# Later slots for the output path, and another order within the slots, in one attention stage of an eight-stage kernel

## The chip, the cores and the metric

The kernel runs on one core of a Trainium2 chip. Its time is the device time of one execution in microseconds (us); the medians are over several executions. Five engines take part: TensorE (PE in the profile, its weight loads PEld), VectorE (DVE), ScalarE (ACT), GpSimd (POOL) and SyncE (SP), which here only issues DMAs. Each engine works off its own list of instructions; they meet at semaphores.

## The reference

The program computes eight residual blocks on x of 8 batches, 256 tokens and 256 channels, in float32:

```python
x = x + L0_attn_a(layernorm(x))    # 16 heads, softmax over tokens
x = x + L0_ffn(layernorm(x))
x = x + L0_attn_b(layernorm(x))
x = x + L0_ffn(layernorm(x))
x = x + L1_attn_a(layernorm(x))    # retention
x = x + L1_ffn(layernorm(x))       # gate, fwht, 1024 wide
x = x + L1_attn_b(layernorm(x))    # the stage that is changed
x = x + L1_ffn(layernorm(x))
```

The changed stage is L1_attn_b. Its attention runs, for every token, over that token's 32 half heads, not over tokens:

```python
q = split(x @ Wq.T) * 8 ** -0.5         # (b, n, 32, 8)
k = split(x @ Wk.T)
v = (x @ Wv.T).reshape(b, n, 16, 16).transpose(0, 2, 1, 3)
att = softmax(nan_to_num(einsum('bnqd,bnkd->bnqk', q, k)))
diff = att[:, :, :16, :16] - lam * att[:, :, 16:, 16:]
out = einsum('bnah,bhnd->bnad', diff, v)
out = out * rsqrt(mean(out * out, -1, keepdims=True) + 1e-5) * (1 - LAM_INIT)
out = out.reshape(b, n, 256) @ Wo.T + bo
```

## The kernel before

All weights and x stay in the on-chip memory. The order of work on every engine is written out by hand. `together` runs a counter n of slots and, within one n, calls the slot functions of four stages one after the other: retention (slots from 0), the first ffn1 (from 64), the token attention (from 128, called B1 here) and the second ffn1 (from 190). A stage sees its own slot g = n - START. `due(g, offset)` gives batch b when g = 8 b + offset, so that a batch comes every 8 slots and an offset tells in which slot of that batch's life a step is placed. Two steps whose offsets agree modulo 8 fall into one slot, and stand there in the order of the lines. A slot has no duration: it only sets the order of the instructions in each engine's list.

In B1 a batch passes these steps, all in `tokens` (and `at_slot`) of each engine:

- `stats` (L1475), `rstd_of` (GpSimd, L778 and L780), `normalise` (L1486), `x_turned` (TensorE, helper at L2261), then the high and low halves of the turned x; `q_out`, `k_out`, `v_out` (helper at L386), their high halves on ScalarE (L1059) and low halves on VectorE (L1491).
- Stores of Q, K and V to DRAM on SyncE (L608, L626) and loads in another layout: `load_q` (L620, eight issues on SyncE, and four on ScalarE, L1089), `load_k` (ScalarE, L1102 and L1104), `load_v` (L632, eight).
- `scores(b,h)` for h = 0 and 1 (L2062, 32 matmuls each), for half of the token groups each; `less_maximum(b,h)` on VectorE (clamp L1502, maximum L1504, difference L1506); `probs(b,h)`, exp on ScalarE (L1068); `weights_of(b,h)` on VectorE (sum L1510, reciprocal L1512, L1514, product L1519, which writes the tile V).
- `turned` (L2075), `attend(b,h)` (L2089), `heads_out` on ScalarE (L1078), `store_out` (ScalarE, L1110) to DRAM, `load_out` back (SyncE, L640).
- The output path: `clipped` (GpSimd, L829), `squares` (ScalarE, L1094), `square_sums` (VectorE, L1525), `token_heads` (GpSimd, L811 to L821, five operations that wait for one another), `a_turned` (TensorE, L2261), high and low halves of aT, `y_out`, `residual` (L1530).

Waits that matter: `scores(b+1,0)` waits for the loads of Q and K; `load_q(b+1)` waits for both halves of `scores(b)`; `turned(b,h)` waits for `weights_of(b,h)`; `x_turned(b)` waits for `normalise(b)`; `squares(b)` waits for the clip, `square_sums(b)` for the squares, `token_heads(b)` for the sums, `a_turned(b)` for the last operation of `token_heads(b)`; `load_out(b)` waits for `token_heads(b-1)`. On TensorE the transposes `x_turned(b+2)` stand directly ahead of `scores(b,0)`.

In the second ffn1 `up` (24 matmuls) stands in its even slots, `down` (12 matmuls) in its odd ones; the gate on ScalarE (L1180), the product on VectorE (L1674) and the halves (L1188, L1678) lie between them. Its first `up` stands in slot 62 of B1 and waits for `x_low` (L1668).

Of the kernel before, what the change touches and what calls it, by code (L numbers as in the profile page):

```python
# [36 lines left out]
TT = S // P  # L37
# [111 lines left out]
def build(nc, T, out):  # L149
    ctx = ExitStack()  # L150
    with ctx:
# [250 lines left out]
        def due(g, offset):  # L402

            b, r = divmod(g - offset, ROUNDS)
            return [b] if r == 0 and 0 <= b < B else []
# [84 lines left out]
        def _(sp):  # L490
# [25 lines left out]
            for s, st in enumerate(STAGES):  # L516
# [83 lines left out]
                if st.kind == "tokens":  # L600
                    def tokens(s):
# [39 lines left out]
                                             o_groups[b % 2, o_row[i]:o_row[i] + 16].rearrange("a (g d) -> g a d", d=16)).then_inc(sig.sem["oload"], 16)  # L641

                        def at_slot(g):
                            for b in due(g, 9):
                                load_out(b)
                            for b in due(g, -7):
                                load_q(b)
                            for b in due(g, 2):
                                load_v(b)
                            for b in due(g, -13):  # L650
                                store(b, "ql", "qstore", "qload", 16 * 3 * GROUP, QT, q_groups)
                            for b in due(g, -12):
                                store(b, "kl", "kstore", "kload", 32, KT, k_groups)
                            for b in due(g, -11):
                                store_v(b)
                        return at_slot
# [19 lines left out]
        def _(pool):  # L676
# [95 lines left out]
            def stage(s, st):  # L772
# [72 lines left out]
                            prepare([A0_JOBS[g]])  # L845

                def tokens_at(g):
                    for b in due(g, -19):
                        rstd_of(b)
                    for b in due(g, 11):  # L850
                        clipped(b)
                    for b in due(g, 13):
                        token_heads(b)
                    for b in due(g, -13):
                        row_bias(b)

                if st.kind == "narrow":
                    return narrow_at
# [63 lines left out]
        def _(act):  # L922
# [125 lines left out]
            def tokens(s, st):  # L1048
# [26 lines left out]
                def heads_out(b, h):  # L1075
                    wait("pv", b, h + 1)
                    wait("ostore", b - 1, 16)
                    act.activation(b1_O[:, 512 * h:512 * h + 512], OT[h][:], ACT.Copy).then_inc(sig.sem["outT"], 1)  # L1078
# [33 lines left out]
                def at_slot(g):  # L1112
                    for b in due(g, 8):
                        turned(b)
                    for h in range(TT):
                        for b in due(g, 9):
                            heads_out(b, h)
                    for b in due(g, 1):
                        probs(b, 0)
                    for b in due(g, 9):  # L1120
                        store_out(b)
                    for b in due(g, -7):
                        load_k(b)
                    for b in due(g, -7):
                        load_q(b)
                    for b in due(g, -16):
                        high(b, x_pair(s, b), pa, "xT", "vp", 1, "xh")
                    for b in due(g, 18):
                        high(b, aT, OT[1], "aT", "y", 1, "ah")
                    for b in due(g, -14):  # L1130
                        high(b, QT, pb, "qp", "qstore", 64, "qh")
                    for b in due(g, -13):
                        high(b, KT, pa, "kp", "kstore", 64, "kh")
                    for b in due(g, 3):
                        probs(b, 1)
                    for b in due(g, -12):
                        v_out(b)
                    for b in due(g, 12):
                        squares(b)
                return at_slot  # L1140

            def ffn0(s):
# [134 lines left out]
        def _(dve):  # L1277
# [189 lines left out]
            def tokens(s, st):  # L1467
# [64 lines left out]
                def at_slot(g):  # L1532
                    for b in due(g, 24):
                        residual(b)
                    for b in due(g, -16):
                        low(b, x_pair(s, b), pa, "xh", "xl")
                    for b in due(g, 1):
                        less_maximum(b, 0)
                    for b in due(g, 2):
                        weights_of(b, 0)  # L1540
                        less_maximum(b, 1)
                    for b in due(g, 18):
                        low(b, aT, OT[1], "ah", "al")
                    for b in due(g, -14):
                        low(b, QT, pb, "qh", "ql")
                    for b in due(g, 13):
                        square_sums(b)
                    for b in due(g, -13):
                        low(b, KT, pa, "kh", "kl")
                    for b in due(g, 4):  # L1550
                        weights_of(b, 1)
                    for b in due(g, -20):
                        stats(b)
                    for b in due(g, -17):
                        normalise(b)
# [276 lines left out]
        def _(pe):  # L1832
# [191 lines left out]
            def tokens(s, st, turn, channels_out, tokens_out, w):  # L2024
# [80 lines left out]
                def at_slot(g):  # L2105
# [10 lines left out]
                    for h in range(TT):  # L2116
                        for b in due(g, h):
                            scores(b, h)
                    for b in due(g, 18):
                        a_turned(b)  # L2120
                    for b in due(g, -14):
                        q_out(b)
                    for b in due(g, -13):
                        k_out(b)
                    for b in due(g, -12):
                        v_out(b)
                return at_slot

            def ffn0(s, turn, tokens_out):
# [334 lines left out]
```

## Time and profile before

| what | value |
|---|---|
| median of 3 runs | 1247.21 us (1240.93 to 1248.68) |
| the profiled execution | 1247.21 us, its span 1245.4 us |
| mean granted clock of TensorE | 0.863 of full speed |
| TensorE matmuls, busy | 1027.8 us, 83% |
| VectorE, busy | 701.1 us, 56% |
| ScalarE, busy | 387.6 us, 31% |
| GpSimd, busy | 319.1 us, 26% |

The span is the time between the first and the last instruction of the profiled execution. The chain of waits starts at the last instruction and goes back at each step to what released it. In the timeline a row has its start, its duration, the engine, the line and the operation; in square brackets stands how long the engine was idle before it and for what. Rows of SPq and ACTq are the issues of DMAs, not the transfers.

### The profile page before, as it was taken

How to read it: one execution, taken by the hardware profiler on the slowest of the kernel's cores; microseconds unless marked ns; L12 is line 12 of the kernel's file. 1: busy time of each engine (PE TensorE's matmuls, PEld its weight loads, DVE VectorE, ACT ScalarE, POOL GpSimd, SP SyncE). 2: the span in 40 equal slices, each digit the busy share in tenths (PEclk: the TensorE clock that was granted, in tenths of full speed). 3: DMA queues.
4: the chain of work that ended last, by engine and by line, in shares of the span. 5: the costliest groups of instructions: out<-in, count | busy, mean ns of one | idle time of the engine just before them, and what ended most of it. 6: DMA issues, size and time to landing. Idle time of an engine off the chain costs nothing.

```text
span 1245.4 us, 21464 instructions
## 1 busy us (share of the span) xinstructions
PE 1027.8 (83%) x8114; PEld 913.4 (73%) x8114; DVE 701.1 (56%) x1410; ACT 387.6 (31%) x711; POOL 319.1 (26%) x356
## 2 busy tenths in 40 slices
PE   3689988657888875678877999998898887799998
PEld 3567655446777774655656999998888887799998
DVE  4478865435445545787775544545566555544443
ACT  2146544413334221134333332332222221233232
POOL 4111301125553582411211022110233333240000
PEclk9689987869999996888896999996677675599999
DMA  7635430000011000075440000143666666210000
GB/s 235 209 121 168 123 106 3 1 1 17 18 34 51 2 1 1 27 202 170 151 130 1 2 1 1 31 105 60 137 116 127 128 125 127 39 35 9 18 19 18
DMA packets 147431, 89.39 MB, mean 72 GB/s; under 512 B 109632, under 2 KB 136256, under 8 KB 146560
## 3 DMA queue, kind: packets, MB, share of 16 engines
q1 hardware_dynamic: 142960, 70.45, 23.4%
q10 hardware_dynamic: 2944, 12.59, 3.5%
q0 software_dynamic: 1424, 4.98, 1.4%
q8 instruction: 65, 1.06, 0.4%
q14 instruction: 38, 0.31, 0.1%
HBM read 54.16 MB, written 33.55 MB: 70 GB/s over the span
## 4 chain that ended last, share of the span: by engine, by line
PE 60%; DVE 21%; issue 6%; SPq 4%; ACT 4%; DMA 3%; POOL 1%; DVEq 0%; POOLq 0%; ACTq 0%
PE SC L386 22%; PE SC L2062 8%; PE OT L386 6%; PE pb L386 6%; PE pa L386 3%; PE OT L1926 3%; DVE mx L1353 3%; PE SC L1881 2%; PE OT L2089 2%; DMA b_Q<-q_groups 2%; PE SC L1910 2%; PE pa L2261 2%; DVE ON L1611 1%; PE OT L2360 1%; SPq L620 1%
## 5 line engine op out<-in xcount | busy, mean ns | idle before, releaser
L386 PE MATMUL SC<-xT_h,w_h 128*128 128x256 f32 x512 | 148.2, 290 | 10.3 <-DVE xT_l L1668 8.0
L386 PE MATMUL SC<-xT_l,w_h 128*128 128x256 f32 x512 | 146.3, 286 | 0.0
L386 PE MATMUL SC<-xT_h,w_l 128*128 128x256 f32 x512 | 145.6, 284 | 0.0
L386 PEld LDWEIGHTS SC<-xT_h,w_h 128*128 128x128 f32 x512 | 98.3, 192 | 13.7 <-DVE xT_l L1668 11.8
L386 PE MATMUL OT<-w,Qs 128*128 128x256 f32 x768 | 104.3, 285 | 2.3 <-DVE Qs L1678 1.4
L1353 DVE TENSOR_REDUCE mx<-SC 128x4 f32<-128x1024 f32 x64 | 78.1, 1221 | 45.2 <-PE SC L1881 44.9
L386 PEld LDWEIGHTS SC<-xT_h,w_l 128*128 128x128 f32 x512 | 98.7, 193 | 0.0
L386 PEld LDWEIGHTS OT<-w,Qs 128*128 128x128 f32 x768 | 96.5, 191 | 2.9 <-DVE Qs L1678 1.6
L386 PEld LDWEIGHTS SC<-xT_l,w_h 128*128 128x128 f32 x512 | 98.2, 192 | 0.0
L1674 DVE TENSOR_TENSOR hidden_f<-SC,silu_gate 128x512 f32<-128x512 f32 x64 | 44.1, 689 | 76.4 <-ACT silu_gate L1180 76.4
L778 POOL TENSOR_SCALAR ve<-mv 128x2 f32<-128x2 f32 x32 | 7.1, 221 | 271.4 <-DVE mv L1308 116.0
L1678 DVE TENSOR_TENSOR Qs<-hidden_f,Qs 128x512 fp32r<-128x512 f32 x64 | 44.3, 693 | 44.7 <-ACT Qs L1188 44.7
L1180 ACT ACTIVATE silu_gate<-SC 128x512 f32<-128x512 f32 x64 | 38.2, 596 | 99.5 <-PE SC L386 99.0
L2062 PEld LDWEIGHTS SC<-Ks,b_Q 96*128 96x128 f32 x256 | 56.1, 310 | 5.1 <-DMA b_Q<-q_groups 4.1
L2062 PE MATMUL SC<-Ks,b_Q 96*128 96x32 f32 x256 | 56.7, 375 | 3.6 <-DMA b_Q<-q_groups 3.6
L2062 PEld LDWEIGHTS SC<-b_K,b_Q 96*128 96x128 f32 x256 | 56.1, 310 | 4.1 <-DMA b_Q<-q_groups 3.0
L2062 PE MATMUL SC<-b_K,b_Q 96*128 96x32 f32 x256 | 56.9, 375 | 2.6 <-DMA b_Q<-q_groups 2.6
L2261 PE MATMUL pa<-ident,xn 128*128 128x128 f32 x160 | 28.8, 309 | 36.6 <-DVE xn L1329 22.4
L1502 DVE TENSOR_SCALAR pr<-SC 128x1024 f32<-128x1024 f32 x16 | 19.6, 1225 | 69.8 <-PE SC L2062 69.8
L1188 ACT ACTIVATE Qs<-hidden_f 128x512 fp32r<-128x512 f32 x64 | 40.4, 632 | 50.6 <-DVE hidden_f L1674 49.8
L2261 PEld LDWEIGHTS pa<-ident,xn 128*128 128x128 f32 x160 | 20.4, 157 | 40.1 <-issue 18.7
L979 ACT ACTIVATE a_pr<-SC 128x1024 f32<-128x1024 f32 x32 | 32.8, 1025 | 43.9 <-PE SC L1910 43.9
(414 smaller groups left out, 2820.3 us busy)
## 6 DMA issues: line engine op xcount, KB each, us to landing
Qs<-q_stack SPq DMA_DIRECT2D x56, 128.0 KB, 2.9
k_stack<-KT_h SPq DMA_DIRECT2D x16, 256.0 KB, 2.6
k_stack<-KT_l SPq DMA_DIRECT2D x16, 256.0 KB, 3.1
q_stack<-QT_h SPq DMA_DIRECT2D x16, 256.0 KB, 2.3
q_stack<-QT_l SPq DMA_DIRECT2D x16, 256.0 KB, 3.2
b_Q<-q_groups SPq DMA_DIRECT2D x64, 64.0 KB
o_groups<-b_O ACTq DMA_DIRECT2D x8, 512.0 KB, 3.0
Qs<-q_stack SPq DMA_DIRECT2D x56, 64.0 KB, 3.0
```

The costliest lines, as they stand in the source:

```text
L386: ins = pe.matmul(out_ap, left[a], right[b], start=first and n == 0, stop=last and n == len(terms) - 1, **more)
L979: act.activation(pr[(b * ROUNDS + r) % len(pr)][:], SC[1][:], ACT.Exp, scale=st.scale).then_inc(sig.sem["probs"], 1)
L1180: act.activation(silu_gate[:], SC[r % 2][:, 0:512], ACT.Silu).then_inc(sig.sem["g_silu"], 1)
L1188: act.activation(joined(hid[r % 2][0][:]), hidden_f[:], ACT.Copy).then_inc(sig.sem["g_hh"], 1)
L1353: dve.tensor_reduce(mx[:, t, m0:m0 + 16].rearrange("p (u g) -> p u g", u=2)[:, :, 2 * k:2 * k + 2], SC[0][:].rearrange("p (u g k) -> p u g ...
L1674: dve.tensor_tensor(hidden_f[:], SC[r % 2][:, 512:1024], silu_gate[:], ALU.mult).then_inc(sig.sem["g_hid"], 1)
L1678: dve.tensor_tensor(joined(hid[r % 2][1][:]), hidden_f[:], joined(hid[r % 2][0][:]).bitcast(F32), ALU.subtract)\
L1881: ins = pe.matmul(SC[0][:, 512 * u + S * (g % 2):512 * u + S * (g % 2) + S], Qr[b % len(Qr)][rows, g, t * P:(t + 1) * P], Kr[b % len(Kr)][ ...
L1910: ins = pe.matmul(to[:, c + t0:c + S], Kr[b % len(Kr)][rows, r, kt * P:(kt + 1) * P], Qr[b % len(Qr)][rows, r, t0:S], start=True, stop=True)
L1926: ins = pe.matmul(OT[0][32 * n:32 * n + 32, t0:S], Vr[b % len(Vr)][:, kt, 2 * r + u, :], p[:, u, kt, t0:S], start=kt == 0, stop=kt == 1, t ...
L2062: ins = pe.matmul(SC[h][:, 32 * n:32 * n + 32], b1_rows(Qg, g), b1_rows(Kg, g), start=True, stop=True)
L2261: ins = pe.transpose(ps[:, c * S + t * P:c * S + t * P + P], src[:, t, c * P:c * P + P], ident[:])
```

## The change

In B1 alone offsets and the order within slots are changed; no operation is added or removed.

- `load_out`: offset 9 to 13; on SyncE it now stands behind `load_q`, `load_v` and the stores of Q and K, ahead of the store of V.
- `clipped` 11 to 16, `token_heads` 13 to 17 (GpSimd), `squares` 12 to 17 (ScalarE), `square_sums` 13 to 17 (VectorE), `a_turned` and the halves of aT 18 to 20.
- `weights_of(b,0)` 2 to 3, `weights_of(b,1)` stays at 4. On VectorE slot 2 held `weights_of(b,0)`, `less_maximum(b,1)`, low(aT), low(Q); it now holds `less_maximum(b,1)` and low(Q). Slot 3 now holds low(K) and `weights_of(b,0)`, slot 4 low(aT), `weights_of(b,1)` and `stats`.
- On ScalarE `probs(b,0)` now stands behind `store_out(b-1)`, `squares(b-2)` and `load_k(b+1)`; on GpSimd `rstd_of` is the last of its function.

```diff
--- before.py
+++ after.py
@@ -641,8 +641,6 @@
                                              o_groups[b % 2, o_row[i]:o_row[i] + 16].rearrange("a (g d) -> g a d", d=16)).then_inc(sig.sem["oload"], 16)
 
                         def at_slot(g):
-                            for b in due(g, 9):
-                                load_out(b)
                             for b in due(g, -7):
                                 load_q(b)
                             for b in due(g, 2):
@@ -651,6 +649,8 @@
                                 store(b, "ql", "qstore", "qload", 16 * 3 * GROUP, QT, q_groups)
                             for b in due(g, -12):
                                 store(b, "kl", "kstore", "kload", 32, KT, k_groups)
+                            for b in due(g, 13):
+                                load_out(b)
                             for b in due(g, -11):
                                 store_v(b)
                         return at_slot
@@ -845,14 +845,14 @@
                             prepare([A0_JOBS[g]])
 
                 def tokens_at(g):
-                    for b in due(g, -19):
-                        rstd_of(b)
-                    for b in due(g, 11):
+                    for b in due(g, 16):
                         clipped(b)
-                    for b in due(g, 13):
+                    for b in due(g, 17):
                         token_heads(b)
                     for b in due(g, -13):
                         row_bias(b)
+                    for b in due(g, -19):
+                        rstd_of(b)
 
                 if st.kind == "narrow":
                     return narrow_at
@@ -1115,18 +1115,18 @@
                     for h in range(TT):
                         for b in due(g, 9):
                             heads_out(b, h)
+                    for b in due(g, 9):
+                        store_out(b)
+                    for b in due(g, 17):
+                        squares(b)
+                    for b in due(g, -7):
+                        load_k(b)
                     for b in due(g, 1):
                         probs(b, 0)
-                    for b in due(g, 9):
-                        store_out(b)
-                    for b in due(g, -7):
-                        load_k(b)
                     for b in due(g, -7):
                         load_q(b)
                     for b in due(g, -16):
                         high(b, x_pair(s, b), pa, "xT", "vp", 1, "xh")
-                    for b in due(g, 18):
-                        high(b, aT, OT[1], "aT", "y", 1, "ah")
                     for b in due(g, -14):
                         high(b, QT, pb, "qp", "qstore", 64, "qh")
                     for b in due(g, -13):
@@ -1135,8 +1135,8 @@
                         probs(b, 1)
                     for b in due(g, -12):
                         v_out(b)
-                    for b in due(g, 12):
-                        squares(b)
+                    for b in due(g, 20):
+                        high(b, aT, OT[1], "aT", "y", 1, "ah")
                 return at_slot
 
             def ffn0(s):
@@ -1534,21 +1534,20 @@
                         residual(b)
                     for b in due(g, -16):
                         low(b, x_pair(s, b), pa, "xh", "xl")
-                    for b in due(g, 1):
-                        less_maximum(b, 0)
-                    for b in due(g, 2):
-                        weights_of(b, 0)
-                        less_maximum(b, 1)
-                    for b in due(g, 18):
-                        low(b, aT, OT[1], "ah", "al")
+                    for b in due(g, 17):
+                        square_sums(b)
+                    for h in range(TT):
+                        for b in due(g, 1 + h):
+                            less_maximum(b, h)
                     for b in due(g, -14):
                         low(b, QT, pb, "qh", "ql")
-                    for b in due(g, 13):
-                        square_sums(b)
+                    for b in due(g, 20):
+                        low(b, aT, OT[1], "ah", "al")
                     for b in due(g, -13):
                         low(b, KT, pa, "kh", "kl")
-                    for b in due(g, 4):
-                        weights_of(b, 1)
+                    for h in range(TT):
+                        for b in due(g, 3 + h):
+                            weights_of(b, h)
                     for b in due(g, -20):
                         stats(b)
                     for b in due(g, -17):
@@ -2116,14 +2115,14 @@
                     for h in range(TT):
                         for b in due(g, h):
                             scores(b, h)
-                    for b in due(g, 18):
-                        a_turned(b)
                     for b in due(g, -14):
                         q_out(b)
                     for b in due(g, -13):
                         k_out(b)
                     for b in due(g, -12):
                         v_out(b)
+                    for b in due(g, 20):
+                        a_turned(b)
                 return at_slot
 
             def ffn0(s, turn, tokens_out):
```

## Rows read from the trace of the kernel before

**Rows 1.** The page: busy time, share of the span and instructions of TensorE.

```profile
PE 1027.8 (83%) x8114; PEld 913.4 (73%) x8114; DVE 701.1 (56%) x1410; ACT 387.6 (31%) x711; POOL 319.1 (26%) x356
```

**Rows 2.** Chain of waits, b = 1: start, duration, engine, tile, line, count.

```profile
887.90 2.75 PE pb L386 x12
...
894.04 1.23 DVE r L1510
...
896.65 0.69 DVE V L1519
...
901.66 6.73 PE SC L2062 x32
```

**Rows 3.** Chain of waits: rows of scores for other batches.

```profile
849.74 6.73 PE SC L2062 x32
...
870.55 6.73 PE SC L2062 x32
...
911.95 7.05 PE SC L2062 x32
...
932.82 6.94 PE SC L2062 x32
...
964.40 7.12 PE SC L2062 x32
...
975.09 7.05 PE SC L2062 x32
...
996.50 6.85 PE SC L2062 x32
...
1028.10 7.12 PE SC L2062 x32
```

**Rows 4.** Timeline, VectorE: KT_l (b = 1), `less_maximum(3,1)`, clamp (b = 5).

```profile
893.09 0.69 DVE L1491 TENSOR_TENSOR KT_l<-pa,KT_h 128x512 fp32r<-128x512 f32 x1 [0.82 <-ACT KT_h L1059]
...
950.09 1.23 DVE L1502 TENSOR_SCALAR pr<-SC 128x1024 f32<-128x1024 f32 x1 [2.11 <-PE SC L2062]
...
952.60 1.22 DVE L1506 TENSOR_TENSOR pr<-pr,m 128x1024 f32<-128x1024 f32 x1
...
1014.01 1.22 DVE L1502 TENSOR_SCALAR pr<-SC 128x1024 f32<-128x1024 f32 x1 [2.11 <-PE SC L2062]
```

**Rows 5.** Timeline, issues of SyncE for b = 3.

```profile
946.95 4.02 SPq L640 DMA_DIRECT2D ON<-o_groups  x4
951.15 5.55 SPq L620 DMA_DIRECT2D b_Q<-q_groups  x8
956.89 7.72 SPq L632 DMA_DIRECT2D scratch<-v_tokens  x8
```

**Rows 6.** Timeline of GpSimd: first and last operation of `token_heads(5)`.

```profile
1054.68 0.30 POOL L811 TENSOR_SCALAR ssqe<-ssq 128x32 f32<-128x32 f32 x1 [6.45 <-DVE ssq L1525]
...
1061.86 1.06 POOL L821 TENSOR_TENSOR ON<-ON,hr 128x512 f32<-128x512 f32 x1 [0.27 <-POOL hr L817]
```

**Rows 7.** Chain of waits from T(7) into the second ffn1.

```profile
1076.31 1.24 DVE pr L1502
...
1085.47 0.61 DVE xT_l L1668
1086.12 4.54 PE SC L386 x24
...
1093.82 2.92 PE SC L386 x24
1096.74 1.93 PE OT L2089 x64
```

**Rows 8.** Timeline: `square_sums(6)` and the issue of `store_out(7)`.

```profile
1084.79 0.69 DVE L1525 TENSOR_REDUCE ssq<-sq 128x32 f32<-128x512 f32 x1
...
1099.32 0.34 ACTq L1110 DMA_DIRECT2D o_groups<-b_O  x1
```

**Rows 9.** Groups of ScalarE by line: the squares.

```profile
L1094 ACT ACTIVATE sq<-ON 128x512 f32<-128x512 f32 x8 | 5.0, 622 | 1.4 <-POOL ON L829 1.4
```

## The prediction

> **What bounds the kernel now.** The head of the page comes first: the tensor engine is busy for 83% of the span [rows 1]. That is an average over eight stages, and the diff touches one of them, the token attention (slots from 128 on, about 840 to 1120 us). So I went to the chain of waits in that stretch. Three moments carry the argument, for each batch b: S(b), when the first half of the scores of b starts (L2062); T(b), when the second half ends; and the way from T(b) to S(b+1). From S to T nothing waits: S(3) = 932.82 to T(3) = 950.09 are 17.3 us [rows 3, 4], two halves of 7.05 and between them the products with V. The stage can lose or gain time between T(b) and S(b+1), and there the chain leaves the tensor engine. For b = 1 it runs T = 887.90, the projections of Q and K, exp, then on VectorE `weights_of(1,1)` (L1510 to L1519, done 897.34), `stats(4)`, on GpSimd the `rstd` of batch 4, `normalise(4)`, on TensorE the transposes of batch 4, and S(2) = 901.66 [rows 2]. The tensor engine is through with its other work by then and waits for `xn`.
>
> The same distance for the other batches [rows 3, 4]: T(0) = 849.74 + 6.73 = 856.47, so 14.1 to S(1); T(2) = 911.95 + 7.05 = 919.00, 13.8 to S(3); T(3) = 950.09, where the clamp on VectorE starts, 14.3 to S(4); T(4) = 975.09 + 7.05 = 982.14, 14.4 to S(5); T(5) = 1014.01, 14.1 to S(6). For b = 3 and 5 the last thing waited for is the load of Q, and the SyncE rows show why it is late: `load_out` starts its four issues at 946.95, and Q's eight start at 951.15, 1.1 us after T(3) [rows 5]. That is the one wait here that the diff plainly shortens.
>
> **Part by part.** *SyncE.* `load_out` goes from ahead of `load_q` to behind `load_q`, `load_v` and the four stores. Q's issues can start at T: at most 1.1 us earlier for b = 3, and similar for b = 5. It is a gain only where Q is last; below it is not.
>
> *VectorE, the large term.* Before, `weights_of(b,0)` stood ahead of `less_maximum(b,1)`, that is ahead of T(b), in time in which VectorE then sat idle for 2.11 us waiting for the scores [rows 4]. Now it is behind. A queue is worked off in order, so all of it moves into the stretch after T, between KT_l and `weights_of(b,1)`; `low(aT)` comes between the two halves. Its length is that of `weights_of(1,1)`: 894.04 to 897.34, 3.3 us [rows 2]. `low` is 0.69 [rows 4]. KT_l ends at 893.78 for b = 1, T + 5.9 [rows 4]; in that batch no transposes of `a_turned` stand ahead of Q's projection, as will be so for all batches afterwards, so I take 5.9 for all. Then, for b of 2 and up, `weights_of(b,1)` ends at T + 5.9 + 3.3 + 0.7 + 3.3 = T + 13.2, and for b below 2, where there is no `low(aT)`, at T + 12.5. From there to S(b+1) it is the way of b = 1: 897.34 to 901.66, 4.3 us [rows 2]. New distances: 16.8 for b = 0 and 1, 17.5 for b = 2 to 4. Less the old ones (14.1, 13.8, 13.8, 14.3, 14.4): +2.7, +3.0, +3.7, +3.2, +3.1, together +15.7. For b = 5 there is no batch 8 to normalise; `turned(5,1)` waits for `part` at T + 13.2 and needs about 1 us (an estimate: eight matmuls, where 24 larger ones take 2.92 [rows 7]), so S(6) comes near T + 14.5: +0.4. For b = 6 there is no KT_l: `less_maximum` 3.7 (950.09 to 953.82 [rows 4]), 3.3, 0.7 and 3.3 end at T + 11; Q's load, with 5.6 us of issues and 7.7 from the last of them to S(4) [rows 3, 5], comes at T + 13.4 and hides that: 0.
>
> The Trainium skill (TensorE: Matmul & The Clock Gate, Architectural detail, on queue depths) says that VectorE's and ScalarE's queues are strictly first in, first out, and that only weight loads on TensorE are pulled forward. By it `weights_of(b,0)` cannot pass the waiting `less_maximum(b,1)`, though its exp is ready. The trace agrees as far as it goes: before the clamp of b = 3 VectorE stood idle for 2.11 us with later work in its list [rows 4]. If it could pass, these terms would be about 0.
>
> *After T(7).* Here the second ffn1 waits: T(7) = 1076.31, `low` of its first batch at 1085.47, its first matmul at 1086.12 [rows 7]. Now VectorE has 3.7 of `less_maximum`, 3.3, 0.7, 3.3 and 0.7 for that `low`, with no gap for exp and no `square_sums`: 1076.31 + 11.7 = 1088.0, against 1086.1: +1.9.
>
> *The output path (clip, squares, head norms, a_turned, y).* `clipped` 11 to 16, `squares` 12 to 17, `square_sums` and `token_heads` 13 to 17, but `a_turned` only 18 to 20. So 5 slots between the head norm and its reader become 3. On GpSimd `token_heads` lasts from 1054.68 to 1062.92, 8.2 us [rows 6]. Inside the stage that is covered. Before T(b) lie the second half (7.05), so `attend(b-1)` ends at T - 7.0; the copy behind it takes 0.65 and the store's issue 0.34 (1098.67 to 1099.32, and 0.34 [rows 7, 8]). The squares of b-2 come then (0.62 [rows 9]), end at T - 5.4, `square_sums` (0.69 [rows 8]) at T - 4.7, and `less_maximum(b,0)` at T - 1.0, still ahead of the clamp of the second half. The head norm is ready 8.2 after the sums, at T + 3.6, while `a_turned` now stands behind Q, K and V, past the K copy at T + 5. It costs nothing there; without that cover each microsecond of lateness would count once per batch.
>
> Under the second ffn1 it is not covered. Slots 65 and 68 are its slots 3 and 6. `attend(7)` takes 1.93 from 1096.74 and ends at 1098.67 [rows 7]; the store of the outputs is issued at 1099.32 for 0.34 [rows 8]; only behind it now do the squares of batch 6 (0.62 [rows 9]) and `square_sums` (0.69 [rows 8]) run, then 8.2 on GpSimd [rows 6]: 1109.3 with 0.1 for each handing over. TensorE meanwhile has one `down` (12 matmuls, 1.5), one `up` (24 matmuls, 2.9, as at 1093.82 [rows 7]), four transposes (0.4, an estimate from 0.12 for one matmul) and one `down`: 6.3, from 1099.3 to 1105.6, and then stands before `a_turned(6)` for 3.7 us. This stage has no other idle time to take it up: it is a loss. The array then restarts slow: 24 such matmuls after a wait took 4.54 instead of 2.92 [rows 7], +1.6. For batch 7 the squares come behind the gate, product and copies of an `up` (three steps of 0.7 each, an estimate from the 0.62 to 0.69 of such tiles [rows 8, 9]); with them, two residuals, the sums and 8.2 the norm is ready 13.5 after that `up`. TensorE has two `up`, three `down`, a `y_out` and transposes in between, 12.1: +1.4. `load_out(7)` waits for the head norm of batch 6, but its clip is still ready before ScalarE comes to the squares.
>
> The Trainium skill (same page, Part 1) says that TensorE's clock falls from 2.4 to 1.2 GHz when it idles and rises after sustained work. The two rows above, 4.54 and 2.92, agree; by them the long wait costs 1.6 more than its own length.
>
> *Moves at nothing.* `a_turned` behind `v_out`: the same four transposes, in time in which TensorE waits for VectorE; uncovered they would cost up to 1 us a batch (estimated from 0.12 to 0.2 for a matmul at either clock [rows 7]). `load_k` ahead of exp(b,0): two issues, each like the 0.34 of the store's or Q's 0.7 [rows 5, 8], hidden in front of T. `rstd_of` behind the head norm on GpSimd: needed near T + 14, while GpSimd is free from T + 4.
>
> Sum: 15.7 + 0.4 + 1.9 + 3.7 + 1.6 + 1.4 = 24.7 us. The profiled execution's own time is 1247.2 (span 1245.4 and 1.8 around it), which is also the median. 1247.2 + 24.7 = 1272.
>
> **Rivals.** *Only VectorE's order counts* (the head norms are ready under the ffn): 15.7 + 0.4 + 1.9 = 18.0, 1265. For it: I placed the squares of batch 6 by the order of ScalarE's queue, and the wait is one of few. *The output path is late inside the stage too*: `load_out` now stands behind eight loads, which end at 964.61 or T + 14.5 [rows 5], and four pairs of stores, at Q's 0.7 an issue about T + 20, and its own four issues end at T + 24, S(b+1) + 6.6. The squares want it clipped at S + 11.3, so it has about 4 us to land. Q's load took 7.7 to land (956.70 to 964.40 [rows 3, 5]). If this one takes as long, it is 3.6 late, 1.0 of that is free before T, and five batches (2 to 6) lose 2.6 each: +13, 1285. Against it: four transfers, where Q's are twelve in two queues. *Not slower*: the load of Q is what binds in truth and VectorE's part lies beside it. The deciding point is a `weights_of(b,1)` that ends by T + 10; then only the queue of SyncE counts, 1.1 us for b = 3 and 5 and up to 0.4 (half of four slow transposes) in five batches: -4, 1243. Against it: the chain of b = 1 [rows 2] has no load in it. *The change doesn't do what it says* in SyncE's part: Q's load becomes early and nobody waits for it; that is already in my forecast.
>
> **Numbers.** Forecast (both VectorE's order and the stall under the ffn) 0.60, 1266 to 1280, from VectorE's sum shortened or lengthened by 10% and the stall between 3 and 9; order alone 0.18; the late output path 0.11, 1280 to 1290; not slower, or only by a fraction of the terms, 0.11. The range from 1260 to 1284 leaves out the last and half of the third. A difference of 1% is about what a measurement of this kernel can tell from none: slower by over 1% 0.89, within 1% 0.08, faster 0.03.
>
> **What would show it.** In the profile after: the chain between T(b) and S(b+1) goes through L1510 twice and then L1475, L780, L1486; the distance is about 17 us for b = 0 to 4, and no wait for b_Q is in it. VectorE's idle time before the clamp of the second half shrinks or goes. Under the second ffn1 TensorE waits some 4 us for L821 before `a_turned`. If `weights_of(b,0)` still ended before T, or S(b+1) still waited for b_Q, the forecast would be wrong in its main term; if there is no wait for L821, in the second.

## The result, and the profile after

| | before | changed |
|---|---|---|
| median | 1246.99 us (4 runs, 1240.93 to 1248.68) | 1278.20 us (4 runs, 1276.56 to 1279.03) |
| ratio, 95% interval | | 1.0257 [1.0222, 1.0294] |
| profiled execution (span) | 1247.21 (1245.4) | 1270.25 (1268.4) |
| mean granted clock | 0.863 | 0.853 |

The changed kernel is slower by 31 us in the medians and by 23 in the profiled executions.

**The way from T(1) to S(2).** The chain of waits of the changed kernel, in the same columns as [rows 2]:

```profile
887.92 2.75 PE pb L386 x12
...
894.15 1.14 DVE r L1510
...
896.67 0.69 DVE V L1519
897.39 1.23 DVE r L1510
...
900.00 0.69 DVE V L1519
900.72 0.77 DVE bst L1475 x2
...
902.35 0.72 POOL rstd L780
...
905.00 6.73 PE SC L2061 x32
```

T(1) is 887.92, nearly the same moment as before. Then `weights_of` appears twice, once for each half (894.15 to 897.36, 897.39 to 900.69), where [rows 2] had it once, and S(2) comes at 905.00 instead of 901.66. For the other batches the chain has these rows of scores, to be set against [rows 3]:

```profile
846.51 6.73 PE SC L2061 x32
...
870.57 6.73 PE SC L2061 x32
...
915.30 7.05 PE SC L2061 x32
...
939.46 6.85 PE SC L2061 x32
...
949.88 7.05 PE SC L2061 x32
...
973.84 6.85 PE SC L2061 x32
...
984.26 7.05 PE SC L2061 x32
...
1008.11 6.85 PE SC L2061 x32
...
1018.52 7.05 PE SC L2061 x32
...
1035.30 2.83 PE pb L386 x12
1038.13 2.14 PE OT L2074 x16
1040.27 6.91 PE SC L2061 x32
```

From T(b) to S(b+1), worked out as in the prediction: 17.3, 17.1, 17.1, 16.9, 16.8 and 14.7 us for b = 0 to 5, where it was 14.1, 13.8, 13.8, 14.3, 14.4 and 14.1. In none of them does the chain hold a wait for b_Q.

**Ahead of T.** The timeline of SyncE, GpSimd, ScalarE and VectorE between S(3) and T(3); the output path there is that of batch 1, and `less_maximum` that of batch 3:

```profile
940.91 3.60 SPq L640 DMA_DIRECT2D ON<-o_groups  x4
...
946.81 0.61 POOL L829 TENSOR_SCALAR ON<-ON 128x512 f32<-128x512 f32 x1 [8.84 <-DMA ON<-o_groups]
...
950.97 0.64 ACT L1094 ACTIVATE sq<-ON 128x512 f32<-128x512 f32 x1 [0.42 <-ACT b_O L1078]
...
951.64 0.69 DVE L1525 TENSOR_REDUCE ssq<-sq 128x32 f32<-128x512 f32 x1 [10.82 <-ACT sq L1094]
952.24 1.21 DVE L1502 TENSOR_SCALAR pr<-SC 128x1024 f32<-128x1024 f32 x1
...
956.97 1.22 DVE L1502 TENSOR_SCALAR pr<-SC 128x1024 f32<-128x1024 f32 x1 [1.00 <-PE SC L2061]
```

The clip is done 3.5 us before ScalarE comes to the squares, the squares end at T - 5.3, and VectorE is through with `less_maximum(3,0)` 1.00 us ahead of T(3) = 956.93 (the same place had 2.11 idle in [rows 4]). The late output path fits in here, as forecast.

**Into the second ffn1.** The chain from T(7), against [rows 7]:

```profile
1099.31 0.70 DVE xT_l L1667
1100.05 4.73 PE SC L386 x24
...
1107.94 2.92 PE SC L386 x24
1110.86 1.93 PE OT L2088 x64
...
1124.32 4.38 PE SC L386 x24
...
1147.65 4.38 PE SC L386 x24
```

The timeline around the head norm of batch 6, and the transposes of batch 7:

```profile
1113.83 0.63 ACT L1094 ACTIVATE sq<-ON 128x512 f32<-128x512 f32 x1 [0.42 <-ACT b_O L1078]
...
1122.55 1.06 POOL L821 TENSOR_TENSOR ON<-ON,hr 128x512 f32<-128x512 f32 x1 [0.27 <-POOL hr L817]
1123.66 0.66 PE L2260 MATMUL OT<-ident,ON 128*128 128x128 f32 x4 [3.69 <-POOL ON L821]
...
1147.00 0.66 PE L2260 MATMUL OT<-ident,ON 128*128 128x128 f32 x4 [1.85 <-POOL ON L821]
```

TensorE stands before `a_turned(6)` for 3.69 us and before `a_turned(7)` for 1.85, and each time the 24 matmuls behind it take 4.38 instead of 2.92. The granted clock of these stretches says why: it was at full speed (2.4 GHz) before each wait and when the transposes began, and at 0.50 (1.2 GHz) from about 1124.2 to 1127.6 and from about 1148.2 to 1151.5.

**Where the time is.** I compare stretches from S(0) on, because nothing ahead of it was changed and it still moves. The rows of S(0) in the two chains, before and changed:

```profile
840.14 6.85 PE SC L2062 x32
```

```profile
836.91 6.85 PE SC L2061 x32
```

By the records of the matmuls, which start up to 0.3 us earlier than these rows, S(0) is at 839.9 and 836.7. From there to the end it was 405.5 us and is 431.8: +26.3. Of these +17.2 lie between S(0) and the first `up` (246.2 to 263.4), and +9.1 behind it (159.3 to 168.4).

### The profile page after: what moved, and what is told of

Read it like the earlier page. It is cut to its first block, busy times and chain, and to the rows that moved or that the text cites. A ratio compares the mean times of both kernels' runs of the same rounds, so it can differ in the third digit from the quotient of the medians.

```text
span 1268.4 us, 21464 instructions
## 1 busy us (share of the span) xinstructions
PE 1039.5 (82%) x8114; PEld 921.8 (73%) x8114; DVE 700.1 (55%) x1410; ACT 388.7 (31%) x711; POOL 320.7 (25%) x356
## 4 chain that ended last, share of the span: by engine, by line
PE 61%; DVE 23%; issue 6%; ACT 4%; POOL 3%; SPq 2%; DMA 1%; DVEq 0%; ACTq 0%; POOLq 0%
PE SC L386 21%; PE SC L2061 9%; PE pb L386 7%; PE OT L386 6%; PE pa L386 3%; DVE mx L1353 3%; PE OT L1925 3%; PE OT L2088 2%; PE SC L1880 2%; PE SC L1909 2%; PE pa L2260 2%; DVE V L1519 2%; DVE r L1510 1%; DVE ON L1610 1%; PE OT L2359 1%
## 5 line engine op out<-in xcount | busy, mean ns | idle before, releaser
L1525 DVE TENSOR_REDUCE ssq<-sq 128x32 f32<-128x512 f32 x8 | 5.5, 684 | 75.8 <-ACT sq L1094 75.8
L892 POOL TENSOR_SCALAR g_ve<-g_mv 128x2 f32<-128x2 f32 x16 | 3.6, 222 | 170.3 <-DVE g_mv L1652 162.5
```

## The experiments

All distances in this table come from the records of the matmuls of scores in each trace, from the end of the last one of the second half to the start of the first one of the next batch. (That end is up to 0.4 us later than the start of the next instruction, by which the prediction counted.) Each ratio below is against executions of the kernel before that were made with it. The last three columns: T(7) to the first `up`, the first `up` to the end, S(0) to the end, in us.

| kernel | b=0 | 1 | 2 | 3 | 4 | 5 | 6 | T(7)-up | up-end | S(0)-end |
|---|---|---|---|---|---|---|---|---|---|---|
| before | 13.7 | 13.4 | 13.6 | 14.4 | 14.1 | 14.1 | 13.2 | 9.9 | 159.3 | 405.5 |
| changed | 17.0 | 16.7 | 16.9 | 16.7 | 16.6 | 14.5 | 12.8 | 11.7 | 168.4 | 431.8 |
| changed, again (e9) | 16.6 | 16.5 | 16.8 | 16.6 | 16.5 | 14.5 | 12.9 | 11.7 | 168.4 | 431.0 |
| e1_weights_late | 16.9 | 16.7 | 17.0 | 16.8 | 16.7 | 14.0 | 12.8 | 12.3 | 159.6 | 422.4 |
| e2_order_back | 13.8 | 14.2 | 15.3 | 15.5 | 15.2 | 14.5 | 13.8 | 11.2 | 167.5 | 420.6 |
| e3_norms_early | 17.0 | 16.7 | 17.8 | 17.8 | 18.1 | 16.7 | 14.0 | 12.6 | 159.5 | 430.3 |
| e4_q_first | 14.1 | 19.9 | 19.5 | 20.4 | 20.5 | 13.3 | 12.5 | 10.8 | 160.3 | 432.2 |
| e5_bias_late | 17.0 | 16.0 | 16.5 | 16.5 | 16.5 | 15.0 | 12.7 | 12.3 | 160.6 | 422.9 |
| e6_sums_first | 13.8 | 13.5 | 20.2 | 19.9 | 19.9 | 17.9 | 15.7 | 13.6 | 168.9 | 443.1 |
| e7_stats_early | 13.6 | 13.0 | 13.1 | 13.1 | 12.7 | 13.0 | 12.3 | 10.9 | 159.1 | 403.0 |
| e8_split_even | 13.5 | 13.3 | 14.0 | 12.3 | 14.0 | 14.0 | 12.7 | 9.8 | 159.6 | 403.6 |

**e1: VectorE's order alone.** Only this, in the kernel before:

```diff
                     for b in due(g, 2):
-                        weights_of(b, 0)
                         less_maximum(b, 1)
...
                     for b in due(g, -13):
                         low(b, KT, pa, "kh", "kl")
-                    for b in due(g, 4):
-                        weights_of(b, 1)
+                    for h in range(TT):
+                        for b in due(g, 3 + h):
+                            weights_of(b, h)
```

> The kernel before with one step moved: on VectorE weights_of(b,0) stands in slot 3 behind low(K) instead of ahead of less_maximum(b,1). Theory (VectorE's order carries the stage's part): weights_of(b,1) ends 3.3 us later behind every T(b), so T(b) to S(b+1) becomes 16.8 to 17.1 us for b = 0 to 4 (from 13.8 to 14.4), about +14, and the first up of the second ffn1 comes 2.6 later: 1263 us. No wait for L821 under the ffn, because the output path is as before. Rival (Q's load or the output path carries it): within 3 us of the kernel before.

Measured: 1270.94 us median, ratio 1.0163 [1.0076, 1.0251]. The distances are 16.7 to 17.0 for b = 0 to 4, those of the changed kernel to 0.2 us, and the stretch under the ffn is that of before (159.6). From S(0) to the end it is +16.9, of the +26.3 of the whole change. Moving one step of 3.3 us on one engine gives all of the loss inside the stage. The median is 24 us above that of the kernel before, more than the 17 expected; in the trace 6.1 of them lie ahead of S(0), which comes at 846.0, where no instruction was moved.

**e2: the order put back, the late output path kept.** In the changed kernel:

```diff
-                    for b in due(g, 17):
-                        square_sums(b)
-                    for h in range(TT):
-                        for b in due(g, 1 + h):
-                            less_maximum(b, h)
+                    for b in due(g, 1):
+                        less_maximum(b, 0)
+                    for b in due(g, 17):
+                        square_sums(b)
+                    for b in due(g, 2):
+                        weights_of(b, 0)
+                        less_maximum(b, 1)
...
-                    for h in range(TT):
-                        for b in due(g, 3 + h):
-                            weights_of(b, h)
+                    for b in due(g, 4):
+                        weights_of(b, 1)
```

> The changed kernel with VectorE's order put back: weights_of(b,0) again ahead of less_maximum(b,1), and square_sums behind less_maximum(b,0) so that there is room ahead of T; load_out, clip, squares, head norms and a_turned keep their late slots. Theory: T to S(b+1) falls to about 13.5 for b = 0 and 1, and to 15.6 for b = 2 to 4, where low(aT) now has to wait for its high half at T + 7.3 before weights_of(b,1) can start; the two waits for L821 under the ffn stay (3.7 and 1.8, with the slow clock after them about 9). In all about 1259, some 18 below the changed kernel. Rival (the late output path carries everything): no more than 5 us below the changed kernel.

Measured: 1264.46 us median, ratio 1.0118 [1.0049, 1.0187]; 13.7 us less than the changed kernel in the medians and 11.2 from S(0) to the end, where 18 were expected; the distances that the expectation names add up to only 11.4 less. They fall about as expected, to 13.8 and 14.2 and to 15.2 to 15.5, and 8.2 of the 9.1 us under the ffn stay (167.5). Why b = 2 to 4 don't come back fully, the timeline shows (the halves of aT):

```profile
964.86 0.59 ACT L1059 ACTIVATE aT_h<-OT 128x512 fp32r<-128x512 f32 x1
965.49 0.69 DVE L1491 TENSOR_TENSOR aT_l<-OT,aT_h 128x512 fp32r<-128x512 f32 x1 [1.23 <-ACT aT_h L1059]
```

`low(aT)` at 20 stands ahead of `weights_of(b,1)` and waits 1.23 us for its high half. In the changed kernel `weights_of(b,0)` covers this wait.

**e3: the output path back at its old slots up to the head norms.** It is the kernel of e1 with `a_turned` and both halves of aT at 20. Of the change it keeps these two things and the place of `weights_of(b,0)`; `square_sums` and the order on ScalarE, GpSimd and SyncE are those of the kernel before:

```diff
-                    for b in due(g, 18):
-                        high(b, aT, OT[1], "aT", "y", 1, "ah")
...
                     for b in due(g, 12):
                         squares(b)
+                    for b in due(g, 20):
+                        high(b, aT, OT[1], "aT", "y", 1, "ah")
...
-                    for b in due(g, 18):
-                        low(b, aT, OT[1], "ah", "al")
...
+                    for b in due(g, 20):
+                        low(b, aT, OT[1], "ah", "al")
                     for b in due(g, -13):
                         low(b, KT, pa, "kh", "kl")
...
-                    for b in due(g, 18):
-                        a_turned(b)
...
                     for b in due(g, -12):
                         v_out(b)
+                    for b in due(g, 20):
+                        a_turned(b)
```

> The changed kernel with only clip, squares, square sums, head norms and load_out at their old slots; VectorE's new order and a_turned at 20 stay. Theory: the stage keeps its 17 us distances, but a_turned(6) and a_turned(7) find their norms ready, so TensorE waits nowhere for L821 and the 9 us lost under the second ffn1 come back, less 0.7 for square_sums ahead of low(x): about 1266 to 1269. Rival (the 9 us come from something else, such as the clock alone): the stretch from the first up to the end stays at 168 us instead of 159.

Measured: 1274.21 us, ratio 1.0196 [1.0121, 1.0270]. The stretch under the ffn is 159.5 us: with early norms TensorE waits nowhere for L821, and the 9 us are gone. So they come from the late norms. But the stage itself, which I had expected at 17 us a batch, took 17.8 to 18.1 and 16.7 for b = 5, and eats most of it. The timeline of VectorE and GpSimd shows one cause (first behind T(2), then behind T(3)):

```profile
935.88 1.26 POOL L795 TENSOR_TENSOR x<-x,bo 128x512 f32<-128x512 f32 x1
936.15 1.04 DVE L1514 TENSOR_SCALAR r<-r,half_scale 128x32 f32<-128x32 f32 x1
...
970.50 0.61 POOL L829 TENSOR_SCALAR ON<-ON 128x512 f32<-128x512 f32 x1 [17.17 <-PE OT L2261]
...
971.09 1.26 POOL L795 TENSOR_TENSOR x<-x,bo 128x512 f32<-128x512 f32 x1
...
971.19 2.41 DVE L1519 TENSOR_TENSOR V<-pr,r 64x512 f32<-64x512 f32 x2
```

Behind T(3) the two products of L1519 take 2.41 us together instead of 1.39, while `row_bias` (L795) runs on GpSimd; behind T(5) they take 2.34. Behind T(2) and T(4) it is L1514 that lies beside `row_bias` and takes 1.04 us instead of 0.24. The clip ahead of `row_bias` was released by TensorE's transposes (17.17 idle): the clip of batch 2 writes the tile that `a_turned` of batch 1 reads, and `a_turned` is later now. So `row_bias` lies beside `weights_of(b,0)`.

**e4: one swap on SyncE in the kernel before.**

```diff
-                            for b in due(g, 9):
-                                load_out(b)
                             for b in due(g, -7):
                                 load_q(b)
+                            for b in due(g, 9):
+                                load_out(b)
```

> The kernel before with one swap: on SyncE load_q stands ahead of load_out in slot 1, nothing else moves. One theory: Q comes up to 1.1 us earlier for b = 3 and 5, and the kernel gains 1 to 3 us (1245). The other: load_out's data come 6 to 8 us later, the clip with them, and on GpSimd row_bias and rstd_of of batch b+3 stand behind the clip; rstd then comes near T + 16 instead of T + 11, the transposes of x wait for it, and each of b = 1 to 4 loses about 4 us: 1263. I hold the second for likelier.

Measured: 1272.73 us, ratio 1.0189 [1.0111, 1.0268]: the second theory, and more than it said: 19.5 to 20.5 us for b = 1 to 4, +6 each. An issue of `load_out` on SyncE, and GpSimd, behind T(2) = 920.2:

```profile
927.62 4.24 SPq L640
...
934.98 0.61 POOL L829 TENSOR_SCALAR ON<-ON 128x512 f32<-128x512 f32 x1 [25.70 <-DMA ON<-o_groups]
935.56 1.27 POOL L795 TENSOR_TENSOR x<-x,bo 128x512 f32<-128x512 f32 x1
...
937.33 0.73 POOL L780 TENSOR_TENSOR rstd<-ve,half_pow 128x2 f32<-128x2 f32 x1 [0.18 <-POOL ve L778]
```

The clip comes at T + 14.8 and `rstd`, which is what TensorE needs, behind it, at T + 17.1. What the expectation missed is the issue of 4.24 us, where the others of `load_out` take some 0.65; in the four batches it is 4.13 to 4.92. For b = 5, where there is no more `rstd`, the gain that was hoped for is there: 13.3 instead of 14.1. So with `load_out` behind `load_q`, either the clip has to go later too, as in the changed kernel, or `rstd` ahead of it, as in e7 below.

**e5: e3 without the overlap.** In e3's kernel:

```diff
-                    for b in due(g, -13):
+                    for b in due(g, -9):
                         row_bias(b)
```

> The kernel of e3_norms_early with GpSimd's row_bias moved from slot 3 (offset -13) to slot 7 (offset -9), where VectorE no longer works on weights_of. In e3 T to S(b+1) was 17.8, 17.8 and 18.1 us for b = 2 to 4, about 1 us more than in the changed kernel, and row_bias (1.3 us, two SBUF inputs) ran on GpSimd while VectorE's product at L1519 took 2.3 to 2.4 us instead of 1.39. Theory (the two engines get in each other's way in SBUF): without the overlap L1519 is back at 1.39 everywhere, the distances of b = 2 to 4 fall to about 17.0 and of b = 5 from 16.7 to about 15.7; 4 us less from S(0) to the end. Rival (the place of square sums and clip makes the difference): L1519 short, distances as in e3.

Measured: 1268.52 us, ratio 1.0194 [1.0161, 1.0226]; 7.4 less than e3 from S(0) to the end, where 4 were expected. The view of L1519, first e3, then e5 (durations of one in ns, min/median/max):

```profile
L1519 DVE TENSOR_TENSOR V<-pr,r x32: 682/689/1707, 867.7 to 1111.5; 64x512 f32<-64x512 f32 x32
```

```profile
L1519 DVE TENSOR_TENSOR V<-pr,r x32: 682/686/690, 867.4 to 1103.7; 64x512 f32<-64x512 f32 x32
```

The slow ones are gone, and the distances with them: 16.5 for b = 2 to 4, 15.0 for b = 5. In e3 the extra time of L1519 and L1514 was 3.6 us in four batches; the rest of the 7.4, with 0.7 in b = 1, where neither was slow, is not traced. It is the nearest thing to the changed kernel with early norms: 422.9 from S(0) to the end, 8.9 less than the changed one. The Trainium skill (SBUF — State Buffer, SBUF: two separate sides) says that VectorE, when it has two inputs in SBUF, and a GpSimd operation that reads SBUF exclude each other for a whole instruction. The trace of e3 agrees within 0.2 us: when the product at 971.19 began, 1.16 us of `row_bias` were left, and it took 1.71 us instead of 0.69.

**e6: only `weights_of(b,0)` put back, `square_sums` left ahead of `less_maximum(b,0)`.** As e2, but in slot 1:

```diff
-                    for b in due(g, 1):
-                        less_maximum(b, 0)
                     for b in due(g, 17):
                         square_sums(b)
+                    for b in due(g, 1):
+                        less_maximum(b, 0)
```

> The changed kernel with only weights_of(b,0) put back ahead of less_maximum(b,1); square_sums(b-2) stays ahead of less_maximum(b,0). Theory: from b = 2 on the sums wait on VectorE for squares that ScalarE makes only behind attend, about T - 5; less_maximum(b,0) then ends at T - 1, its exp at T, and weights_of(b,0) again lies behind T, now even ahead of less_maximum(b,1). So b = 0 and 1 are back at 13.5 to 13.9 us, but b = 2 to 4 stay at 17 or above, against 15.3 in e2_order_back: square sums and late squares are a second cause that the order of weights_of hides. Rival (only the place of weights_of counts): 15.3 for b = 2 to 4 too.

Measured: 1287.57 us in one execution, so only its trace is used. b = 0 and 1, which have no square sums ahead of them, are back at 13.8 and 13.5; b = 2 to 4 take 19.9 to 20.2, three more than in the changed kernel. VectorE in the batch with T = 959.7:

```profile
954.39 0.69 DVE L1525 TENSOR_REDUCE ssq<-sq 128x32 f32<-128x512 f32 x1 [10.55 <-ACT sq L1094]
954.99 1.22 DVE L1502 TENSOR_SCALAR pr<-SC 128x1024 f32<-128x1024 f32 x1
...
959.85 1.22 DVE L1510 TENSOR_REDUCE r<-pr 128x32 f32<-128x1024 f32 x1 [1.12 <-ACT pr L1068]
...
963.18 1.23 DVE L1502 TENSOR_SCALAR pr<-SC 128x1024 f32<-128x1024 f32 x1
```

The sums wait 10.55 us for late squares, and the first half of the softmax misses the room ahead of T; `weights_of(b,0)` then delays even the clamp of the second half, by 3.5 us. With the sums ahead of `less_maximum(b,0)` and squares this late, its old place would have been worse than its new one (443.1 against 431.8 us from S(0) to the end).

**e7 and e8: a version that takes x off the chain.** From the kernel before (e7), with e4's swap:

```diff
                     for b in due(g, 2):
                         weights_of(b, 0)
                         less_maximum(b, 1)
...
+                    for b in due(g, -21):
+                        stats(b)
                     for b in due(g, -13):
                         low(b, KT, pa, "kh", "kl")
                     for b in due(g, 4):
                         weights_of(b, 1)
                     for b in due(g, -20):
-                        stats(b)
-                    for b in due(g, -17):
                         normalise(b)
...
-                    for b in due(g, -19):
+                    for b in due(g, -21):
                         rstd_of(b)
```

> A try at a better kernel, from the one before: stats(b+3) ahead of low(K) in slot 3, where VectorE waits anyway, rstd ahead of the clip on GpSimd, normalise directly behind weights_of(b,1), and load_q ahead of load_out. x is then no longer the last thing S(b+1) waits for; Q's load is (5.6 us of issues and 7.7 to land): 13.3 us for b = 0 to 6, from 13.7 to 14.4. About 4 us less than before from S(0) to the end, 1243. If load_out, now late, holds up squares and head norms (as the clip held up rstd in e4), distances grow instead.

Measured: 1243.31 us median of 10 runs against 1245.86 of 19, ratio 0.998 [0.9955, 1.0005]. The distances are 12.3 to 13.6, where 13.3 was forecast, and from S(0) to the end it is 2.5 us less than before. That is not told apart from no change by the ratio. What limits it now is Q's load, for which every S(b+1) waits, and for b = 3 and 5 `load_v`, which has slid behind `load_out` and holds up the products with V between S and T:

```profile
926.90 4.46 SPq L640
...
937.45 2.86 DMA scratch<-v_tokens
...
956.28 7.85 DMA b_Q<-q_groups
```

e8 is e7 with Q's issues shared evenly:

```diff
-                                for i in (0, 1, 2) if t3 < 2 else (0, 1):
+                                for i in (0, 1):
...
-                        for i in (3,) if t3 < 2 else (2, 3):
+                        for i in (2, 3):
```

> e7_stats_early with Q's twelve issues shared 6 and 6 between SyncE and ScalarE instead of 8 and 4. If Q's load is bound by its issues, it lands 1.4 us earlier and T to S(b+1) falls to about 12.2, where TensorE's own work (11.6 us) and weights_of stop it; 7 us less than e7, 1236. If it is bound by the transfers, the distances stay at 13.3; and ScalarE's two more issues delay the high half of Q and exp(b,1) by up to 1.3 us, which could then show as 0.5 us a batch.

Measured: 1247.59 us, ratio 0.9997 [0.9964, 1.0031]. The 7 us didn't come: b = 3 reached 12.3, and there the chain already goes through ScalarE's six issues (950.33 to 954.50) and the halves of aT and Q behind them; but b = 2, 4 and 5 took 14.0. For b = 2 the chain shows why:

```profile
922.40 10.05 DMA b_Q<-q_groups
```

The transfer took 10.05 us from its last issue, and 10.12 and 10.13 for b = 4 and 5, where it was 6.8 to 8.3 for b = 0 to 5 in e7. What the issues gained, the transfers took back. There is no version here that beats the kernel before by a difference that can be measured.

**e9: the size, once more.** The changed kernel itself, with no edit.

> The changed kernel unchanged, for its size. Its profiled execution took 1270.3 us and its four timed ones 1276.6 to 1279.0, while the traces show 26.3 us more than before from S(0) to the end (431.8 against 405.5). One theory: 26 is the change's effect, and the 31 between the medians of four runs holds some 5 us of the variation ahead of S(0), where S(0) lay between 844.7 and 856.5 us in six traces of kernels that are the same up to there: then this median comes out between 1268 and 1276, ratio 1.018 to 1.024. The other: timed executions really lose 5 us more than the profiled one: 1277 to 1280 again, ratio 1.025.

Measured: 1277.85 us median of 6 (1270.61 to 1280.19) against 1247.62 of 11, ratio 1.0240 [1.0198, 1.0282]. Its trace has 431.0 us from S(0) to the end, like the first. So 25.5 to 26.3 us of the loss are seen in two traces, of executions at 1270 and 1273, against one trace of the kernel before; eight of the nine executions without a trace lie at 1276.6 to 1280.2. Where these lose some 5 more is open: their mean granted clocks are 0.842 to 0.849, those of the two traces 0.853 and 0.849, and no trace shows in which stage it falls. It need not be the stage that was changed: the work ahead of S(0), where the change moves nothing, takes between 834.2 and 846.0 us in the eleven traces, a spread larger than these 5 us. (The expectation gives 844.7 to 856.5 for six of them; the spread is right, the moments are some 10.5 too late.)

## Why the prediction was right, and where it was not

**VectorE's order, forecast +15.7 for b = 0 to 4.** Right in mechanism, and in size within 0.9. By the chain it was 3.2 + 3.3 + 3.3 + 2.6 + 2.4 = +14.8, and e1 alone shows it. The distances came at 16.8 to 17.3 where I had written 16.8 and 17.5. I was 0.4 to 0.7 too high for b = 2 to 4: the way from the end of `weights_of` to S(b+1) took 3.9 there instead of the 4.3 of b = 1, whose four transposes ran at a granted clock of 0.50 (1.12 us against 0.66 at full clock), and for b = 3 and 4 `weights_of(b,1)` itself ended 0.2 to 0.3 earlier.

**b = 5, forecast +0.4.** Measured +0.6 (14.7 against 14.1), by a mechanism that I had half missed: `y_out(3)` waits for `low(aT)`, which now stands in VectorE's queue behind `weights_of(5,0)`, and runs its 12 matmuls in 2.83 us at a granted clock of 0.50, then `turned` in 2.14. In e3, with the product slowed as well, the same path made 16.7 out of it.

**b = 6 at nothing.** Right in size (by the table it fell by 0.4), but not for the reason given, so this was luck. The prediction let Q's load come last at T + 13.4 and hide VectorE's work. In the changed kernel the chain before S(7) holds no load of Q; it goes from `low(aT)` through `y_out` (its 12 matmuls from 1065.62 for 2.93, again at a granted clock of 0.50) and `turned` (from 1068.55 for 2.28), and happens to end at T + 13.0.

**T(7) to the first `up`, forecast +1.9.** Measured 11.7 against 9.8 by the chain, +1.9.

**The output path inside the stage, forecast hidden.** Right: 1.00 us to spare before T where I had worked out 1.0. The late `load_out` landed near S + 7, well ahead of its use, so the rival of a late output path did not occur: it had given the load 7.7 us to land, as Q's, and the load took 2.3 (944.51 to 946.81). e6 shows how close it was.

**The stall under the ffn, forecast 3.7 and 1.4, with 1.6 of slow clock behind the first.** The waits were 3.69 and 1.85. The term that was missing is the one behind the second wait, which also was 0.45 longer than forecast: I had given it no slow clock, and its 24 matmuls took 4.38 instead of 2.92, +1.5. 5.5 of waiting and 2.9 of slow clock are 8.4 of the 9.1 measured; the sum had 6.7. That this part is the norms' was shown by e3 and e5 (159.5 and 160.6 without it) and by e2 (167.5 with it and the order put back).

**The swap on SyncE.** Right that it would bring nothing, since Q's load was no longer waited for; e4 adds what I did not see, that with the clip at its old slot the same swap delays `rstd` on GpSimd and costs some 6 us in each of four batches.

**The sum.** Forecast 24.7, measured 26.3 and 25.5 from S(0) to the end in two traces, and 31 in the medians, inside the range of 1260 to 1284. The terms as measured in the first trace (14.8, 0.6, -0.4, 1.9, 5.5 and 2.9) add up to 25.3; the other 1.0 is not traced. The 5 us between the traces and the medians belong to no step of the sum and are left open, so 1278 lies in the range partly by luck.

## What to carry to other kernels

In an order written by hand, a step's cost depends on which side of the late wait it stands: 3.3 us of VectorE were free ahead of the end of the scores and cost 2.4 to 3.3 us a batch behind it, with no instruction added. Look on every engine at what is idle just before the instruction that ends the chain, and keep work there. And when the steps of one path are moved by different numbers of slots, check the smallest gap that is left in each stage that it runs under: a slot is an order and no time, and three slots were plenty in one stage and 3.7 us short in the next.

## What the runs showed of the hardware that was not expected

- TensorE was at full clock and busy up to 1145.1, waited 1.85 us, started again at full clock at 1147.0, and some 1.2 us later its granted clock fell to 0.50 (1.2 of 2.4 GHz) for some 3.3 us: 24 matmuls in 4.38 us instead of 2.92.
- VectorE's product of two SBUF tensors took up to 1.71 us instead of 0.69 beside one GpSimd operation of 1.26 us; e5, which moved only that operation, lost the effect. In the same trace of e3 a small operation (L1514) took 1.04 us instead of 0.24.
- One of `load_out`'s four issues on SyncE took 4.46 us in e7, and 4.13 to 4.92 in e4, instead of some 0.65, where it followed Q's eight directly. An issue is not always cheap for the queue that makes it.
- With its twelve issues shared 6 and 6 instead of 8 and 4, Q's load took 9.4 to 10.1 us from the last issue to landing in the chain of e8, against 6.8 to 8.3 in e7.
